# A fused transformer block on eight cores: first stage by token pairs in banks of their own, its norms on VectorE, its projection copies on two engines

**Trace summary.** One profiled execution on the slowest core, in us unless ns is written; L12 is line 12 of the kernel. 1 busy time (PEld: TensorE's weight loads), 2 busy tenths in 40 slices (PEclk: granted clock), 3 DMA queues, 4 the chain that ended last, 5 costly groups with the idle time before them and its releaser, 6 DMA issues.

```text
span 113.4 us, 1974 instructions; the slowest of 8 cores (111.9 to 113.4 us)
## 1 busy us (share of the span) xinstructions
PE 104.7 (92%) x584; PEld 83.2 (73%) x584; DVE 91.8 (81%) x281; ACT 69.0 (61%) x159; POOL 61.8 (54%) x102
## 2 busy tenths in 40 slices
PE   4997889999999879999999999979999999999990
PEld 2366577556888568788889888955786877799990
DVE  0537996577689999999999849897899999989741
ACT  4024546858797767447864876757978753684410
POOL 4230006468645242679697686877063479798600
PEclk9999999999999999999999999999999999999999
DMA  3999950000000000000000000000000000000031
GB/s 99 194 284 318 313 209 0 0 0 6 0 3 3 0 0 0 0 0 6 3 0 0 0 0 6 3 0 0 0 0 0 6 0 0 3 0 34 15 98 46
DMA packets 2459, 4.67 MB, mean 41 GB/s; under 512 B 400, under 2 KB 912, under 8 KB 2448
## 3 DMA queue, kind: packets, MB, share of 16 engines
q1 hardware_dynamic: 2448, 4.54, 13.2%
HBM read 4.02 MB, written 0.52 MB: 40 GB/s over the span
## 4 chain that ended last, share of the span: by engine, by line
PE 56%; DVE 24%; ACT 9%; issue 5%; POOL 4%; POOLq 0%; DVEq 0%; ACTq 0%
PE gu_ps L1463 13%; PE side_ps L1389 6%; PE dn_ps L1496 6%; PE gu_ps L1550 6%; PE side_ps L1346 6%; PE side_ps L1496 4%; PE h_ps L1477 3%; PE h_ps L1346 3%; DVE h L981 2%; ACT L483 2%; DVE hmax L988 2%; PE side_ps L1545 2%; PE dn_ps L1409 2%; DVE wgu_lo L959 1%; ACT sT L512 1%
## 5 line engine op out<-in xcount | busy, mean ns | idle before, releaser
L1463 PE MATMUL gu_ps<-wgu_hi,xT_hi 128*128 128x512 f32 (+1 forms) x48 | 15.8, 411 | 1.2 <-DVE xT_lo L963 1.2
L326 POOL TENSOR_TENSOR wst<-wk,wscale 128x1024 f32<-128x1024 bf16 (+2 forms) x5 | 9.5, 1914 | 13.2 <-DVE wk L829 13.2
L364 POOL TENSOR_TENSOR hq<-hk,hs 128x512 f32<-128x512 bf16 (+1 forms) x16 | 12.6, 792 | 5.8 <-DVE hk L829 5.5
L1463 PE MATMUL gu_ps<-wgu_hi,xT_lo 128*128 128x512 f32 (+1 forms) x48 | 14.2, 377 | 0.0
L1463 PE MATMUL gu_ps<-wgu_lo,xT_hi 128*128 128x512 f32 (+1 forms) x48 | 14.2, 376 | 0.0
L338 POOL TENSOR_TENSOR h<-h,hinv 128x512 f32<-128x512 f32 (+1 forms) x16 | 12.3, 789 | 2.2 <-DVE hinv L1005 2.2
L353 POOL TENSOR_TENSOR xq<-xk,xs 128x256 f32<-128x256 bf16 x8 | 5.3, 663 | 13.1 <-DVE xk L829 13.1
L587 ACT ACTIVATE silu<-gu_ps 128x256 f32<-128x256 f32 (+1 forms) x24 | 8.6, 364 | 6.2 <-PE gu_ps L1463 6.1
L1496 PE MATMUL dn_ps<-wd_hi,hT_hi 128*128 128x256 f32 x36 | 10.9, 304 | 0.2 <-DVE hT_lo L970 0.2
L603 ACT ACTIVATE hT_hi<-h_ps 128x512 fp32r<-128x512 f32 (+1 forms) x16 | 7.6, 485 | 5.1 <-PE h_ps L1477 5.0
L1463 PEld LDWEIGHTS gu_ps<-wgu_hi,xT_hi 128*128 128x128 f32 x48 | 7.9, 188 | 3.4 <-DVE xT_lo L963 2.0
(11 more groups left out here) (134 smaller groups left out, 275.2 us busy)
## 6 DMA issues: line engine op xcount, KB each, us to landing
wst<-in_w_gate_up_dram SPq DMA_DIRECT2D x2, 512.0 KB, 6.8
wst<-in_w_down_dram SPq DMA_DIRECT2D x2, 352.0 KB, 9.6
X<-in_x_dram SPq DMA_DIRECT2D x2, 256.0 KB, 3.3
out_dram<-X SPq DMA_DIRECT2D x4, 128.0 KB, 1.9
wst<-in_w_gate_up_dram SPq DMA_DIRECT2D x1, 384.0 KB, 8.6
params<-in_small_dram SPq DMA_DIRECT2D x1, 272.0 KB, 9.7
wspT<-in_w_spin_t_dram SPq DMA_DIRECT2D x1, 256.0 KB, 5.1
wjT<-in_w_j_t_dram SPq DMA_DIRECT2D x1, 256.0 KB, 6.5
```

The costliest lines, as they stand in the source:

```text
L326: last = nc.gpsimd.tensor_tensor(blocks(wst[k][:, 0:n]), blocks(wk[k][:, 0:n].bitcast(BF16)), per_block(wscale[:, k, 0:nb], nb), ALU.mult)
L364: last = nc.gpsimd.tensor_tensor(blocks(hq[:, s, at]), blocks(hk[:, s, at].bitcast(BF16)), per_block(hs1[:, s, b0:b1], b1 - b0), ALU.mult)
L1463: last = nc.tensor.matmul(gu_ps[:, to], left[:, n % DEPTH, c], right[:, c, to], start=(k == 0 and c == 0), stop=(k == 2 and c == C - 1))
```

**Timings so far.**

- time, median of 3 runs: 115.06 us (114.91 to 115.15)
- span of the profiled execution, slowest core (core 2): 113.4 us
- spans of the 8 cores: 111.9 to 113.4 us
- TensorE multiplications busy: 104.7 us (92%)
- VectorE busy: 91.8 us (81%)
- ScalarE busy: 69.0 us (61%)
- GpSimd busy: 61.8 us (54%)

**Task.**

```python
x = x + attn_a(layernorm(x))
x = x + ffn(layernorm(x))
x = x + attn_b(layernorm(x))      # a state-space scan with 16 states
x = x + ffn(layernorm(x))

def attn_a(x, W_spin, b_spin, W_global, W_J, beta):
    s = x @ W_spin.T + b_spin
    global_influence = mean(s, over tokens) @ W_global.T
    scores = (s @ W_J.T) @ s.T / sqrt(256)
    return tanh(beta * (s + global_influence + softmax(scores) @ s))

def ffn(x, w_gate, w_up, w_down):         # 704 hidden features
    h = silu(_fp4(x) @ _fp4(w_gate).T) * (_fp4(x) @ _fp4(w_up).T)
    return _fp4(h) @ _fp4(w_down).T
```

**Patch.** The projections go into four banks, one for each pair and half. ScalarE copies half 0 of each pair and VectorE half 1, each with its sum over 256 tokens; a new VectorE call adds the sums of the two pairs. All four norms of the first stage are made on VectorE, and its two bias calls go. The warming reads a column of ones that VectorE writes, and is one call of 256 columns shorter. The J projection of a pair waits for that pair's copies only. ScalarE's first table load stands behind its two `lnT` copies. The order of calls is new in all lists; the core of it is shown for the first stage, and further back mostly neighbours change places.

```diff
+        warm = sb("warm", [P, 1])
-        sumT = sb("sumT", [P, C])
+        sums, sumT = sb("sums", [P, C, PAIRS]), sb("sumT", [P, C])
+        ST = [[bank[:, 0:PT] for bank in pair] for pair in (H, G)]
 # ScalarE
-            def a_norm(t):
-                act.wait_ge(normA["bias_done"], t // 2 + 1)
-                nc.scalar.activation(lnA[:, t], X[:, t], ACT.Identity, bias=normA["bias"][:, t:t + 1],
-                                     scale=normA["rstd"][:, t:t + 1]).then_inc(normA["ln_done"], 1)
-            def a_sT(o):
-                if o == 0:
+            def a_sT(p):
+                if p == 0:
                     act.wait_ge(small_loaded, 16)
-                act.wait_ge(a_sT_ready, C * (PAIRS - 1) + o + 1)
-                nc.scalar.activation(sT[:, o], H[o], ACT.Identity, bias=bsp[:, o:o + 1],
-                                     accum_out=sumT[:, o:o + 1]).then_inc(a_sT_done, 1)
+                at = slice(p * PT, (p + 1) * PT)
+                act.wait_ge(a_sT_ready, C * p + 1)
+                nc.scalar.activation(sT[:, 0, at], ST[p][0], ACT.Identity, bias=bsp[:, 0:1],
+                                     accum_out=sums[:, 0, p:p + 1]).then_inc(a_sT0_done, 1)
...
-            tables(EXP_LN)
-            a_norm(0)
             a_lnT(0)
-            a_norm(2)
             a_lnT(1)
+            load_exp_ln()
+            s_expA()
             a_sT(0)
             a_sT(1)
+            a_eT(0)
+            a_eT(1)
             w_code(0)
-            a_eT(0)
+            w_code(1)
+            a_exp(0)
+            a_exp(1)
             a_stok(0)
+            a_gi()
             a_stok(1)
...
 # VectorE
+            def a_sT(p):
+                if p == 0:
+                    dve.wait_ge(small_loaded, 16)
+                at = slice(p * PT, (p + 1) * PT)
+                dve.wait_ge(a_sT_ready, C * p + 2)
+                nc.vector.tensor_scalar(sT[:, 1, at], ST[p][1], bsp[:, 1:2], None, ALU.add, ALU.add,
+                                        accum_out=sums[:, 1, p:p + 1]).then_inc(a_sT1_done, 1)
+            def a_sum():
+                dve.wait_ge(a_sT0_done, PAIRS)
+                dve.wait_ge(a_sT1_done, PAIRS)
+                nc.vector.tensor_tensor(sumT[:], sums[:, :, 0], sums[:, :, 1], ALU.add).then_inc(a_sum_done, 1)
+            nc.vector.memset(warm[:], 1.0).then_inc(warm_set, 1)
...
-            a_bias(0)
             a_aggr(2)
             a_aggr(3)
+            a_norm(0)
             a_norm(1)
+            a_norm(2)
             a_norm(3)
-            a_bias(1)
             w_max(0)
+            a_sT(0)
+            w_max(1)
+            a_sT(1)
+            w_max(2)
+            a_sum()
             w_s1(0)
-            w_max(1)
             w_inv(0)
+            w_s1(1)
+            w_inv(1)
+            s_negA()
+            w_s1(2)
             w_y(0)
-            w_s1(1)
-            w_max(2)
-            w_inv(1)
-            w_s1(2)
+            w_y(1)
+            a_nmax(0)
             w_max(3)
-            w_y(1)
+            w_shift(0)
+            a_nmax(1)
...
 # TensorE
-                project(H[o][:, at], wspT, o, lnT[:, :, at]).then_inc(a_sT_ready, 1)
+                project(ST[p][o], wspT, o, lnT[:, :, at]).then_inc(a_sT_ready, 1)
             def a_eT(h):
-                pe.wait_ge(a_sT_done, C)
+                pe.wait_ge(a_sT0_done, h + 1)
+                pe.wait_ge(a_sT1_done, h + 1)
             def stay_warm(columns):
-                nc.tensor.matmul(G[0][:, 0:columns], ident[:], ident[:, 0:1].to_broadcast([P, columns]), start=True, stop=True)
-            pe.wait_ge(ident_done, 1)
+                nc.tensor.matmul(G[0][:, 0:columns], warm[:].to_broadcast([P, P]), warm[:].to_broadcast([P, columns]),
+                                 start=True, stop=True)
+            pe.wait_ge(warm_set, 1)
             for _ in range(WARM_UP):
                 stay_warm(BANK)
             pe.wait_ge(normA["mv_done"], 2)
             stay_warm(BANK // 2)
-            pe.wait_ge(normA["rstd_done"], 1)
-            stay_warm(BANK // 2)
             a_lnT(0)
+            a_lnT(1)
             a_sT(0)
-            a_lnT(1)
             a_sT(1)
             a_sT(2)
             a_sT(3)
-            a_stok(0)
             a_eT(0)
             a_eT(1)
+            a_score(0)
+            a_score(1)
+            a_stok(0)
+            a_gi()
             a_stok(1)
-            a_score(0)
-            a_gi()
-            a_score(1)
             a_score(2)
             a_probT(0)
+            a_score(3)
             a_probT(1)
-            a_score(3)
             a_av(0)
```

More of the change, by code:

```diff
@@ L406, in _ @@
             x_veps(2)
+            x_veps(3)
             x_rstd(2)
-            x_veps(3)
             x_rstd(3)
+            w_q(4)
             x_q(2)
-            w_q(4)
             f_y(0)
@@ L415, in _ @@
             f_q(0)
-            f_q(1)
             f_y(2)
             f_y(3)
+            f_q(1)
             f_q(2)
@@ L423, in _ @@
             f_q(4)
+            f_q(5)
             s_veps(0)
@@ L427, in _ @@
             f_y(7)
-            f_q(5)
+            f_q(6)
             s_veps(1)
-            f_q(6)
             s_rstd(1)
@@ L433, in _ @@
             s_skip(0)
+            s_skip(1)
             s_skip_add(0)
-            s_skip(1)
+            s_skip_add(1)
             s_veps(2)
@@ L444, in _ @@
             x_q(4)
-            s_skip_add(2)
             x_veps(5)
             x_rstd(5)
+            s_skip_add(2)
+            s_skip(3)
             x_q(5)
@@ L464, in _ @@
             f_y(12)
+            f_q(11)
             f_y(13)
-            f_q(11)
             f_q(12)
@@ L484, in tables, with load_exp_ln @@
                     loaded[0] = name
+            def load_exp_ln():
+                tables(EXP_LN)
             def normalise(norm, i, w, t, to):
@@ L675, in _ @@
             a_tanh(1)
+            w_copy(2)
             a_probT(2)
-            w_copy(2)
+            a_probT(3)
             w_copy(3)
             x_norm(0)
-            a_probT(3)
+            w_code(4)
+            x_norm(1)
             w_copy(4)
-            x_norm(1)
             x_code(0)
-            a_tanh(2)
             w_copy(5)
             w_copy(6)
+            a_tanh(2)
             x_T(0)
@@ L693, in _ @@
             x_norm(2)
+            x_norm(3)
             f_silu(1)
-            x_norm(3)
+            f_silu(2)
             x_code(2)
-            f_silu(2)
             f_silu(3)
-            f_silu(4)
             x_T(2)
             x_code(3)
+            f_silu(4)
+            w_copy(7)
             f_silu(5)
+            f_silu(6)
             f_code(0)
-            f_code(1)
-            w_copy(7)
-            f_silu(6)
             f_silu(7)
             x_T(3)
+            f_code(1)
+            w_copy(8)
             f_silu(8)
-            w_copy(8)
             f_code(2)
@@ L716, in _ @@
             f_silu(9)
-            f_hT(2)
+            f_silu(10)
             f_code(4)
             f_code(5)
-            f_silu(10)
+            f_hT(2)
             f_silu(11)
@@ L723, in _ @@
             f_hT(4)
-            tables(EXP_LN)
+            load_exp_ln()
             s_lnT(0)
+            f_hT(5)
             f_code(6)
@@ L739, in _ @@
             s_zabs(2)
+            s_zabs(3)
+            s_exp(1)
             s_zrelu(2)
             s_zrelu(3)
-            s_zabs(3)
-            s_exp(1)
             s_log(1)
@@ L746, in _ @@
             s_dA(1)
+            s_zrelu(4)
             s_zabs(4)
+            x_code(4)
             s_zabs(5)
-            x_code(4)
-            s_zrelu(4)
             s_zrelu(5)
             s_exp(2)
-            s_log(2)
             s_lnT(3)
             x_T(4)
-            s_zrelu(6)
+            s_log(2)
             s_zabs(6)
@@ L760, in _ @@
             s_dA(2)
+            s_log(3)
+            s_zrelu(6)
             s_zrelu(7)
-            s_log(3)
             x_code(5)
@@ L772, in _ @@
             f_silu(16)
+            f_silu(17)
             f_code(8)
-            f_silu(17)
+            x_code(7)
+            f_code(9)
             f_silu(18)
-            f_code(9)
-            x_code(7)
             x_T(7)
@@ L784, in _ @@
             f_silu(21)
+            f_hT(9)
             f_silu(22)
             f_code(12)
+            f_silu(23)
+            f_hT(10)
             f_code(13)
-            f_hT(9)
-            f_hT(10)
-            f_silu(23)
             f_code(14)
@@ L1059, in _ @@
             a_stats(3)
-            a_bias(0)
             a_aggr(2)
             a_aggr(3)
+            a_norm(0)
             a_norm(1)
+            a_norm(2)
             a_norm(3)
-            a_bias(1)
             w_max(0)
+            a_sT(0)
[3 more added lines that the diff above has]
+            a_sum()
             w_s1(0)
-            w_max(1)
             w_inv(0)
+            w_s1(1)
+            w_inv(1)
+            s_negA()
+            w_s1(2)
             w_y(0)
-            w_s1(1)
-            w_max(2)
```

(163 more changed lines are left out.)

34 lines of the change are left out of this document (9 added, 25 removed).

**After the run.** Run time went up by 10.3%.

The changed kernel takes 126.88 us (126.68 to 126.93) where the kernel before takes 115.08 us: a ratio of 1.1033, with a 95% interval of 1.1001 to 1.1065. It is slower by 11.8 us, far outside the range of the prediction. In each of its four executions some cores had a low TensorE clock (8, 6, 4 and 2 of them), and the slowest core, which sets the time, was always one of these.

The account below looks back on a forecast made before the run. The chain of waits was taken to follow TensorE, leaving it for ScalarE at one place until about 28 us. The 2.4 us gained, less some tenths, gave 115.06 - 2.2 = 112.9 us, range 111.9 to 114.3.

Parts of the forecast that it names:

- The gain of the first stage: From the start to the last score: its end moves from 27.69 to near 25.3 us, 2.4 us gained.
- its own terms: First stage: 1.6 us from separate banks, 0.6 us from earlier projections; J projections from 12.3, stok transposes handing back 0.66 us.
- The step that failed: From the first stage to the end: TensorE, busy 19.59 of 20 us, carries the earlier start on, 2.2 us in all.
- some tenths: Behind the first stage: the loss in the order of VectorE and GpSimd, leaving 2.2 of 2.4 us gained.
- 1.3 us more on VectorE: First stage, listed against the gain: about 1.3 us of added VectorE work.
- The strongest way to a slower time: Before 40 us: late weights' quantising delays transposes, eating the gain; new order behind loses 0.4 us: 115.5 us; slower 0.06 overall.

**Why the prediction was wrong.**

The prediction was 112.9 us, faster by 2.2; measured are 126.88, slower by 11.8. The main cause is the new order of calls: with the calls in the order of before and all else of the change in place, save that TensorE waits for the copies of both pairs at once, the kernel takes 115.07 us, ratio 0.9997 [0.9979, 1.0015]; without that wait it is 0.999 [0.9965, 1.0015]. About half of the 11.8 us is lost at the full TensorE clock, which the order is shown to cost; the other half is a fall of that clock, which goes with the order, but what in the order brings it isn't shown. "At full clock" means below a core whose mean granted clock is 0.99 or more.

**The gain of the first stage was mostly right.** It said that the last score would end, and the first product of attention weights and tokens begin, near 25.3 us instead of 27.69, which is 2.4 us; its own terms (J projections from 12.3 instead of 15.2, less 0.66) give 2.2. On a core of the changed kernel that kept the full clock (warming filled with zeros, nothing else changed) the J projections begin at 12.59 and that product at 25.53:

```profile
25.53 1.89 PE L1426 MATMUL dn_ps<-stok,probT 128*128 128x256 f32 x8
...
29.14 0.79 ACT L559 ACTIVATE wk<-wst 128x704 uint16<-128x704 uint16 x1 [1.53 <-DVE wst L878]
...
29.84 0.58 ACT L543 ACTIVATE probT<-h_ps 128x512 f32<-128x512 f32 x1
...
30.54 0.47 DVE L906 SCALAR_TENSOR_TENSOR sg<-dn_ps,rinv,sg 128x256 f32<-128x256 f32 x1
...
31.16 1.97 PE L1426 MATMUL dn_ps<-stok,probT 128*128 128x256 f32 x8 [2.86 <-DVE sg L906]
```

The same calls in the kernel before:

```profile
25.57 1.09 ACT L543 ACTIVATE probT<-h_ps 128x512 f32<-128x512 f32 x2 [0.65 <-PE h_ps L1399]
...
27.53 1.89 PE L1409 MATMUL dn_ps<-stok,probT 128*128 128x256 f32 x8
...
29.46 0.48 DVE L898 SCALAR_TENSOR_TENSOR sg<-dn_ps,rinv,sg 128x256 f32<-128x256 f32 x1 [0.97 <-PE dn_ps L1409]
...
30.13 1.93 PE L1409 MATMUL dn_ps<-stok,probT 128*128 128x256 f32 x8
```

**The step that failed** was that, because TensorE is busy for 19.59 of the 20 us from 40 to 60 us, "an earlier start is carried on to the end, less some tenths lost between in the order of VectorE and GpSimd". The rows above show it lost at the very next product: the first one ends at 27.4, VectorE reaches the mix behind it (`sg`) at 30.54, and TensorE, which has only transposes to fill in, stands still for 2.86 us. In the kernel before the mix followed its product at once (29.42, 29.46), and the second product began at 30.13, earlier than here. "Some tenths", 0.2 us in its sum, are 6.5 us at full clock (median spans of 119.2 us with the new order and 112.7 with the old, both with TensorE waiting for the copies of both pairs): 4.0 by the order ahead of the first gate and up projection, 2.1 by the order behind it, each measured with the other half old. The prediction looked at the sum of VectorE's work and not at which calls stand ahead of the one TensorE waits for: `w_y(4)` has moved from behind the first mix to ahead of it, and `w_max(4)` and `w_y(2)` from ahead of the second row maximum to behind it, so that they too delay that mix. Nor is it VectorE's list alone. The second product also waits for ScalarE's copy `probT` of the second transposed attention weights. That has moved behind `w_code(3)`, which waits for VectorE's `wst`, and ends at 30.42 instead of 26.66: the mix ends the wait only some 0.6 us later, and moving the mix forward alone would win no more than that there. Which of the moved calls costs how much was read from these rows; no run moved them one by one.

**The cost of overlap was left out.** The prediction counted 1.3 us more on VectorE; it is 9.6 us busier, 2.9 of which stay with the old order. A small scaling of 44 numbers a partition takes 1.53 us instead of 0.18 when it is issued under a GpSimd multiplication, and ends 0.04 us behind it. In the kernel before the calls mostly missed each other, and VectorE also had idle time in that part (8.60 of 13 us busy from 19 to 32 us) to take up what didn't. With the old order and the new first stage such a call still takes 1.31 us, and the time is that of before: there TensorE's wait for the mix doesn't stand behind it. The strongest way to a slower time, as the prediction told it, named the right engines and the stretch ahead of 40 us, but had TensorE wait for the quantised weights and not for the mix, and ended at 115.5 us; it let the loss only eat the gain and cost 0.4 us.

**The clock was taken for granted.** It stood at 1.00 in every row of the kernel before, and the prediction had no term for it. It fell to 0.81 at 13 us. The cores of the profiled execution, all with the low clock, took 124.4 to 125.2 us; in the two kernels that differ from this one in the warming alone, the 7 cores that kept the full clock took 117.9 to 118.9 us, and cores of the kernel before take 112.7. So about half of the 11.8 us is the order at full clock and half is the clock. Why it fell is shown in part only:

- it isn't the warming: with zeros as operand it fell in 4 of 4 executions, with the old warming in 4 of 4, and with the new warming in the kernel before in 0 of 10;
- it goes with the new order of the calls ahead of the first gate and up projection: kernels with it, the changed one among them, had the low clock on some core in 28 of 31 executions, and kernels with the old one, the kernel before among them, in 1 of 73. The closest pair ran on one chip, both with the new first stage and with TensorE waiting for both pairs: new order ahead and old behind 9 of 9, the reverse 1 of 4;
- the unbroken run of TensorE's multiplications near 12.5 us, which the new first stage brings, may add to it: with the new order, the clock fell in 8 of 8 executions without a pause there and in 1 of 4 with one, all on one chip. A pause doesn't keep the clock by itself, though: on another chip, with it and with the rest of the order old, the clock fell in 9 of 9. Nor do transposes put among the multiplications help (6 of 6).

What in that order brings it down stays open. TensorE is busy without a break from 9 to 20 us in the kernel with the old order and no pause as well, and that one kept the clock in 10 of 10, on a chip where the new order was not tried.

**The new first stage itself is worth nearly nothing.** With the old order and without the pause, the first gate and up projection starts at 39.66 us instead of 40.41, and the time is 0.999 [0.9965, 1.0015] of that before. VectorE, which got 2.9 us more to do (94.7 against 91.8 us busy), is what the chain follows there.

**What to carry to other kernels.**

When engines run fixed lists, ask for each wait of the busiest engine which calls stand ahead of the one that ends it, in that other engine's list, and how long they really take at that place; a gain upstream is lost at the first such call that stands too far back. Where such a wait stands behind short VectorE calls on SBUF, look whether they lie under long GpSimd calls, as here 0.18 us became 1.53; what moving them into GpSimd's gaps would give was not measured. Move new functions and new order in two steps, so that each can be timed. On all eight cores read each core's span with its own clock: a mean over cores, or the slowest core alone, mixes two losses that need different cures.

**What was not expected of the hardware.**

The granted clock has a level of 0.81. In the profiled executions it came at 12 to 17 us from the start, and stayed (0.81 in every stretch to 124 us on a core of the changed kernel). With the new order ahead of the first gate and up projection and the old one behind, a core that had it took 126.3 us and one that hadn't 117.9, in the same execution. It can take groups of cores that aren't a die (2, 3, 6 and 7, while 0, 1, 4 and 5 keep theirs or nearly, in the kernel warmed with zeros). With the changed kernel's J projections waiting for both pairs, TensorE stood still for 2.55 us on all eight cores, and on three of them the clock then went to 0.50, the 1.2 GHz level, for some 3 us; on one, the next eight multiplications took 3.44 us, where those of the kernel before took 1.93. The other five cores did not have it.
